# A convolution chain with a position term: the term only in the columns it changes, behind the first tap, and a constant per channel elsewhere

## The chip, the cores and the metric

The kernel runs on the 8 cores of one Trainium2 chip, one image on each; the cores exchange nothing. The metric is the device time in microseconds of the slowest core. A page of the profile shows one execution on that core.

## The reference

The input has 8 images of 16 channels and 512 x 512 pixels, fp32. Three blocks follow each other, each with two 3x3 convolutions (16 to 16 channels, zero padding). A position term is added at the end, the same for every image:

```python
def block(x, w1, b1, w2, b2):            # three times
    return conv3x3(relu(conv3x3(x, w1) + b1), w2) + b2 + x

idx = arange(512)
rel = tril(idx[:, None] - idx[None, :])              # row minus column, 0 right of the diagonal
threshold = abs(L_multiplier * init_L)
pos = maximum(rel.max(axis=-1), threshold)[:, None]
nd = log(abs(c * rel) + 1) / (log(abs(c * pos) + 1) + 1e-6)
h = relu(nd[..., None] * W1[0] + b1)                 # 32 hidden values per pixel
out = x + (einsum('qkm,mh->qkh', h, W2) + b2).transpose(2, 0, 1)[None]
```

Right of the diagonal `rel` is 0, so `nd` is 0 and `h` is `relu(b1)` there: the term is one constant per channel.

## The kernel before

The six convolutions are numbered c = 0 to 5; the result of convolution c is level L = c + 1. An image is worked through in 32 steps k per convolution. A step covers 16 rows of the image as four tiles f = 0 to 3 of 32 partitions (two image rows by 16 channels), in two strips h. TensorE is used as eight independent pieces of 64 x 32. For each f and h a matmul multiplies a weight block of 64 x 32 with 64 partitions of image rows over up to 512 columns, and adds into one of three pairs of PSUM banks (`sums(j)`, `j` the number of the step in the whole order; bank pairs are used in turn, `wait_banks`). fp32 matmuls appear in the trace as two instructions each.

The rows that a tile of four needs lie in two SBUF tiles: `near(L, k)` and `far(L, k)`. Half of the f tiles read near (t = 0), the other half far (t = 1). For a convolution with odd c a step is three taps (column shifts 0, 1, 2), each of eight matmuls; for c = 0, 2 and 4 (`SHARED`) most steps are taken over 256 even and 256 odd columns with a shared product in bank 6, five groups of eight 256-column matmuls.

The order of all 192 steps is written out by hand as `JOBS`: a fill, a period "054321" of convolutions, and a drain that ends in "4345454555". TensorE walks this list. The other engines walk the same list in their own programs:

- ScalarE (`scalar`): reads the shared product (L592), makes the relu levels and their far copies (L600 to L612), makes the far tile of level 4 (L658), completes some far tiles (`hand_on`, L620), and computes the 32 hidden values of the position term by row groups (`hidden_rows`, L582) in the tile `hidden`, or, for every other step of the last ones, in the no longer used `near` tiles of level 0.
- VectorE (`vector`): adds the shared product (L710), makes the residual levels 2, 4 and 6 out of PSUM (`residual_level`, L741), far copies (L754), pair sums (L771), some completions of far tiles (L779).
- GpSimd: completes most far tiles, far(L, k) from near(L, k+1) (`hand_on`, L522), and makes pair sums (L512). So far(5, k) is whole only when convolution 4's step k+1 is made and copied.
- SyncE: issues loads, stores (L403) and the completions of the last far tiles (L336).

Level 5 has two near slots, five far slots. ScalarE's copy for level 4 waits until the store of the output five steps earlier has landed, as output rows are made in place in the far tiles of level 4.

In a step of convolution 5 TensorE runs, in this order: `wait_banks`; then `position(k, ...)`, which waits for the hidden rows of k (`hidden_made`), issues eight matmuls over all 512 columns with the weights `w2` (L416) as the start of the accumulation, and signals `hidden_read`; then the wait for near and, ahead of the t = 1 half of the first tap, the wait for far; then three taps (L488). The last step (k = 31) is cut into two parts of 256 columns (`PARTS`). VectorE then adds `final_bias` (convolution 5's bias plus b2) and the residual in one instruction per strip, 128 x 512 (L741), into the far tile of level 4, which is stored.

At the start VectorE copies first far tiles (L785) and computes `final_bias` (L791); TensorE first runs warming matmuls (L500) and then the first steps of convolution 0, in the order 0, 0, 0, 0, 1, 1.

## Time and profile before

| | |
|---|---|
| runs | 518.25, 519.07 (median) and 542.28 us |
| profiled execution | 523.03 us |
| its span on core 2, the slowest | 521.1 us |
| TensorE busy | 504.9 us, 97% |
| VectorE, ScalarE, GpSimd busy | 375.0, 375.2, 375.7 us, 72% each |
| HBM read and written | 35.15 and 18.16 MB, 102 GB/s over the span |

The span runs from the first to the last instruction on the core. In timeline rows the first number is the start in us, the second the length in us, and a bracket at the end gives the idle time of that engine ahead of the row with what ended it. The durations of matmuls overlap each other, since eight pieces of the array work at once: the distance between starts of groups, not the length of a row, is what a group costs.

### The profile page before, as it was taken

How to read it: one execution, taken by the hardware profiler on the slowest of the kernel's cores; microseconds unless marked ns; L12 is line 12 of the kernel's file. 1: busy time of each engine (PE TensorE's matmuls, PEld its weight loads, DVE VectorE, ACT ScalarE, POOL GpSimd, SP SyncE). 2: the span in 40 equal slices, each digit the busy share in tenths (PEclk: the TensorE clock that was granted, in tenths of full speed). 3: DMA queues.
4: the chain of work that ended last, by engine and by line, in shares of the span. 5: the costliest groups of instructions: out<-in, count | busy, mean ns of one | idle time of the engine just before them, and what ended most of it. 6: DMA issues, size and time to landing. Idle time of an engine off the chain costs nothing.

```text
span 521.1 us, 28114 instructions; the slowest of 8 cores (509.3 to 521.1 us)
## 1 busy us (share of the span) xinstructions
PE 504.9 (97%) x12688; PEld 340.5 (65%) x12688; DVE 375.0 (72%) x411; ACT 375.2 (72%) x450; POOL 375.7 (72%) x358
## 2 busy tenths in 40 slices
PE   8979999999999999999999999999999999999985
PEld 2445666776545576777677788767767457788643
DVE  3457595988768887888778888778888567864232
ACT  3756769776678777778777677777776785788792
POOL 2333878689776888888888988878898677776330
PEclk9999999999999999999999999999999999999999
DMA  8984632434324433333344334344321121112124
GB/s 216 250 242 106 180 105 83 144 122 120 107 92 146 145 125 114 136 127 95 133 145 144 100 135 129 88 133 145 103 56 54 43 64 44 45 63 65 44 102 144
DMA packets 20087, 60.36 MB, mean 116 GB/s; under 512 B 3616, under 2 KB 4384, under 8 KB 19968
## 3 DMA queue, kind: packets, MB, share of 16 engines
q1 hardware_dynamic: 19680, 58.10, 35.8%
q8 instruction: 100, 1.64, 1.3%
q10 hardware_dynamic: 288, 0.46, 0.4%
q14 instruction: 19, 0.16, 0.1%
HBM read 35.15 MB, written 18.16 MB: 102 GB/s over the span
## 4 chain that ended last, share of the span: by engine, by line
PE 88%; DVE 4%; issue 2%; DMA 2%; ACT 2%; POOL 1%; SPq 0%; DVEq 0%; ACTq 0%; POOLq 0%
PE ps L488 83%; PE ps L416 5%; DVE near L741 1%; DMA near<-x 1%; DMA out<-far 1%; ACT hidden L582 1%; DVE far L741 1%; DVE near L710 0%; DVE w L699 0%; ACT near L600 0%; ACT shared_sb L592 0%; DVE far L754 0%; POOL far L522 0%; DVE far L779 0%; POOL far L538 0%
## 5 line engine op out<-in xcount | busy, mean ns | idle before, releaser
L488 PE MATMUL ps<-near,w 64*32 64x512 f32 (+1 forms) x5432 | 463.3, 476 | 3.8 <-issue 3.8
L488 PE MATMUL ps<-far,w 64*32 64x512 f32 (+1 forms) x5432 | 464.0, 477 | 0.7 <-issue 0.4
L522 POOL COPY far<-near 32x1028 f32<-32x1028 f32 x285 | 310.0, 1088 | 114.1 <-ACT near L600 58.8
L488 PEld LDWEIGHTS ps<-near,w 64*32 64x32 f32 x5432 | 232.2, 106 | 80.5 <-issue 28.2
L488 PEld LDWEIGHTS ps<-far,w 64*32 64x32 f32 x5432 | 216.7, 105 | 69.7 <-issue 32.3
L600 ACT ACTIVATE near<-near 128x1024 f32<-128x1024 f32 x76 | 80.5, 1060 | 97.6 <-DVE near L710 95.3
L710 DVE TENSOR_TENSOR near<-ps,shared_sb 128x1024 f32<-128x1024 f32 x76 | 99.8, 1313 | 60.7 <-ACT shared_sb L592 50.4
L741 DVE SCALAR_TENSOR_TENSOR near<-ps,small_sb,far 128x512 f32<-128x512 f32 x128 | 91.2, 762 | 32.9 <-PE ps L488 32.7
L771 DVE TENSOR_REDUCE near_sums<-near 128x512 f32<-128x1024 f32 x77 | 96.5, 1254 | 5.9 <-DVE near L741 5.3
L610 ACT ACTIVATE far<-near 128x1024 f32<-128x1024 f32 x76 | 80.6, 1060 | 2.4
L582 ACT ACTIVATE hidden<-large_sb,small_sb 128x512 f32<-128x512 f32 (+56 forms) x116 | 69.6, 650 | 0.1
L512 POOL TENSOR_TENSOR far_sums<-far 128x512 f32<-128x512 f32 x56 | 61.4, 1096 | 8.5 <-DVE far L779 0.7
L488 PE MATMUL ps<-near_sums,w 64*32 64x256 f32 x608 | 53.5, 376 | 1.7 <-ACT shared_sb L592 1.6
L592 ACT ACTIVATE shared_sb<-ps,small_sb 128x512 f32<-128x512 f32 x76 | 51.0, 671 | 5.7 <-PE ps L488 5.7
L741 DVE SCALAR_TENSOR_TENSOR far<-ps,final_bias,far 128x512 f32<-128x512 f32 (+1 forms) x66 | 45.9, 749 | 12.5 <-PE ps L488 12.5
L488 PE MATMUL ps<-far_sums,w 64*32 64x256 f32 x608 | 54.5, 377 | 0.2 <-issue 0.2
L658 ACT ACTIVATE far<-near 128x1026 f32<-128x1026 f32 x32 | 33.6, 1051 | 8.7 <-DVE near L741 6.5
L416 PE MATMUL ps<-hidden,large_sb 64*32 64x512 f32 x464 | 35.6, 590 | 3.1 <-DVE far L741 1.6
L754 DVE COPY far<-near 128x1026 f32<-128x1026 f32 x32 | 31.3, 979 | 3.8
L605 ACT ACTIVATE near<-ps,small_sb 128x1024 f32<-128x1024 f32 x20 | 24.7, 1233 | 9.1 <-PE ps L488 6.2
L488 PEld LDWEIGHTS ps<-near_sums,w 64*32 64x32 f32 x608 | 25.5, 106 | 7.9 <-ACT shared_sb L592 3.3
L612 ACT ACTIVATE far<-ps,small_sb 128x1024 f32<-128x1024 f32 x20 | 24.4, 1221 | 0.0
(34 smaller groups left out, 106.7 us busy)
## 6 DMA issues: line engine op xcount, KB each, us to landing
out<-far SPq DMA_DIRECT2D x31, 514.0 KB, 4.7
near<-x SPq DMA_DIRECT2D x29, 514.0 KB, 5.6
far<-x SPq DMA_DIRECT2D x29, 514.0 KB, 4.6
far_sums<-near_sums SPq DMA_DIRECT2D x80, 64.0 KB, 2.4
near<-x SPq DMA_DIRECT2D x12, 128.5 KB, 5.3
far<-kept SPq DMA_DIRECT2D x10, 128.5 KB, 2.6
w<-weights SPq DMA_DIRECT2D x5, 192.0 KB, 7.7
kept<-near SPq DMA_DIRECT2D x14, 64.2 KB, 3.7
```

The lines of the kernel that those rows point to most:

```text
L416: mm = pe.matmul(to[quad(f), h, at:at + count], w2[half(h), :], rows(k)[half(h), f, at:at + count], start=True, stop=False)
L488: mm = pe.matmul(tile, w_sb[c][half(h), i, t, cut, :], src[half(h), f // 2, first:first + count], start=start and L < CONVS, stop=stop)
L512: return nc.gpsimd.tensor_tensor(to, both[:, :, 0, :], both[:, :, 1, :], ALU.add)
L522: nc.gpsimd.tensor_copy(out=far(L, k)[q, :, :], in_=near(L, k + 1)[q, :, :]).then_inc(quads_in(L, k), 16)
L582: nc.scalar.activation(rows(k)[:, f, 0:width], dist_sb[:, at:at + width], ACT.Relu, bias=b1, scale=row_sb[:, which:which + 1]).then_inc(hi ...
L592: nc.scalar.activation(shared_sb[:, n % 2, :, :], shared, ACT.Identity, bias=bias_sb[:, c:c + 1]).then_inc(shared_read, 1)
L600: nc.scalar.activation(to, to, ACT.Relu).then_inc(near_made[L], 1)
L610: nc.scalar.activation(far(L, k)[:, :, 1:COLS + 1], to, ACT.Copy).then_inc(far_made[L], 1)
L658: nc.scalar.activation(far(L, k)[:, :, 0:WIDTH - 1], near(L, k)[:, :, 0:WIDTH - 1], ACT.Copy).then_inc(far_made[L], 1)
L710: nc.vector.tensor_tensor(by_parity(L, k, near(L, k)), sums_by_parity(j, c, k), both, ALU.add).then_inc(added[c], 1)
L741: made = nc.vector.scalar_tensor_tensor(out=compact[:, strip, :, :] if last else to[:, strip, :, at], in0=sums_by_parity(j + part, c, k)[: ...
L771: return nc.vector.tensor_reduce(to, src.rearrange("p s o n -> p s n o"), mybir.AxisListType.X, ALU.add)
```

## The change

Step k of convolution 5 computes the position term only in columns below `reached(k)` = 388 + 4k. The rest of the columns lie right of the diagonal for all rows of the step and get the constant. The term's matmuls stand behind the first tap (both halves), which now starts the accumulation. The constant is W2 applied to relu(b1): VectorE makes `unreached` = max(b1, 0); ahead of the fourth step of the list TensorE multiplies it with `w2`, four matmuls of one column into bank 6; VectorE adds `final_bias` and keeps the sum in a second column. VectorE's residual addition of convolution 5 is cut in two per strip for k = 0 to 30: columns that the term reaches with the first bias, the others with the second; k = 31 stays whole. `w2` moves from the large table of constants to the small one, which is loaded at the start. Two waits for `constant_read` guard bank 6 and the new bias.

```diff
+CONSTANT_AT = 3
+POSITION_AFTER = 0
+def reached(k):
+    return COLS - P + 4 * (k + 1)
...
@@ position, in the program of TensorE
                         mm = pe.matmul(to[quad(f), h, at:at + count], w2[half(h), :], rows(k)[half(h), f, at:at + count],
-                                       start=True, stop=False)
+                                       start=False, stop=False)
+            def constant():
+                pe.wait_ge(unreached_made, 1)
+                for f in range(TILES):
+                    mm = pe.matmul(ps[quad(f), 2 * SUMS, 0:1], w2[half(0), :], unreached[half(0), :], start=True, stop=True)
+                mm.then_inc(constant_done, 1)
@@ conv, in the program of TensorE
                 wait_banks(j, c, k)
-                if L == CONVS:
-                    position(k, to, begin, end - begin)
...
-                                               start=start and L < CONVS, stop=stop)
+                                               start=start, stop=stop)
+                    if n == POSITION_AFTER and L == CONVS:
+                        position(k, to, begin, min(end, reached(k)) - begin)
...
             for j, (c, k) in enumerate(JOBS[:-1]):
+                if j == CONSTANT_AT:
+                    constant()
                 conv(j, c, k)
@@ residual_level, in the program of VectorE
+                    ends = reached(k) // 2 if L == CONVS else PLANE
                     for strip in range(2):
                         made = nc.vector.scalar_tensor_tensor(
-                            out=compact[:, strip, :, :] if last else to[:, strip, :, at], in0=sums_by_parity(j + part, c, k)[:, strip, :, at], scalar=bias,
-                            in1=old[:, strip, :, at], op0=ALU.add, op1=ALU.add)
+                            out=compact[:, strip, :, :] if last else to[:, strip, :, 0:ends], in0=sums_by_parity(j + part, c, k)[:, strip, :, at if last else slice(0, ends)], scalar=bias,
+                            in1=old[:, strip, :, at if last else slice(0, ends)], op0=ALU.add, op1=ALU.add)
+                        if ends < PLANE:
+                            made = nc.vector.scalar_tensor_tensor(
+                                out=to[:, strip, :, ends:PLANE], in0=sums_by_parity(j, c, k)[:, strip, :, ends:PLANE], scalar=final_bias[:, 1:2],
+                                in1=old[:, strip, :, ends:PLANE], op0=ALU.add, op1=ALU.add)
@@ start of the program of VectorE
-            nc.vector.tensor_tensor(final_bias[:, :], bias_sb[:, 5:6], out_bias, ALU.add).then_inc(final_bias_made, 1)
+            nc.vector.tensor_scalar(unreached[:, :], b1, 0.0, None, ALU.max).then_inc(unreached_made, 1)
+            nc.vector.tensor_tensor(final_bias[:, 0:1], bias_sb[:, 5:6], out_bias, ALU.add).then_inc(final_bias_made, 1)
...
             for j, (c, k) in enumerate(JOBS):
+                if j == CONSTANT_AT:
+                    dve.wait_ge(constant_done, 1)
+                    nc.vector.tensor_tensor(final_bias[:, 1:2], ps[:, 2 * SUMS, 0:1], final_bias[:, 0:1],
+                                            ALU.add).then_inc(constant_read, 1)
```

## Rows read from the trace of the kernel before

**Rows 1.** Table of cores: span and mean granted TensorE clock, core 2

```profile
core 2: 521.1 us, clock 0.999
```

**Rows 2.** The page: engines' busy time, and engines' shares of the chain

```profile
PE 504.9 (97%) x12688; PEld 340.5 (65%) x12688; DVE 375.0 (72%) x411; ACT 375.2 (72%) x450; POOL 375.7 (72%) x358
...
PE 88%; DVE 4%; issue 2%; DMA 2%; ACT 2%; POOL 1%; SPq 0%; DVEq 0%; ACTq 0%; POOLq 0%
```

**Rows 3.** The chain in order of time, steady stretch: start us, us, what

```profile
277.57 14.21 PE ps L488 x350
291.77 0.86 PE ps L416 x14
```

**Rows 4.** Timeline of PE, last step, first part: position term, then taps

```profile
512.19 0.67 PE L416 MATMUL ps<-near,large_sb 64*32 64x256 f32 x16
512.62 0.41 PE L488 MATMUL ps<-far,w 64*32 64x256 f32 x2
```

**Rows 5.** Timeline of PE, drain, steps 26, 28 and 30 of convolution 5

```profile
480.73 1.23 PE L416 MATMUL ps<-hidden,large_sb 64*32 64x512 f32 x15
...
481.95 0.63 PE L488 MATMUL ps<-far,w 64*32 64x512 f32 x4
...
497.44 1.09 PE L416 MATMUL ps<-hidden,large_sb 64*32 64x512 f32 x16 [1.52 <-issue]
498.30 0.62 PE L488 MATMUL ps<-far,w 64*32 64x512 f32 x2
...
508.75 1.09 PE L416 MATMUL ps<-hidden,large_sb 64*32 64x512 f32 x16 [1.61 <-DVE far L741]
```

**Rows 6.** Timeline of POOL, copies that complete far tiles, steady stretch and drain

```profile
301.45 3.22 POOL L522 COPY far<-near 32x1028 f32<-32x1028 f32 x3 [2.01 <-ACT near L600]
...
479.77 3.22 POOL L522 COPY far<-near 32x1028 f32<-32x1028 f32 x3 [0.44 <-POOL far_sums L512]
...
496.51 1.50 POOL L522 COPY far<-near 32x1028 f32<-32x1028 f32 x1 [5.28 <-ACT near L605]
...
506.27 1.50 POOL L522 COPY far<-near 32x1028 f32<-32x1028 f32 x1 [5.49 <-ACT near L605]
```

**Rows 7.** Timeline of ACT: hidden rows in the steady stretch, then the drain

```profile
311.93 0.97 ACT L582 ACTIVATE hidden<-large_sb,small_sb 128x192 f32<-128x192 f32 x2
...
492.78 1.06 ACT L658 ACTIVATE far<-near 128x1026 f32<-128x1026 f32 x1 [2.08 <-DMA out<-far]
...
496.20 1.15 ACT L612 ACTIVATE far<-ps,small_sb 128x1024 f32<-128x1024 f32 x1
...
507.12 1.49 ACT L582 ACTIVATE hidden<-large_sb,small_sb 128x508 f32<-128x508 f32 x2
```

**Rows 8.** DVE: groups by form (busy us, mean ns), then its timeline

```profile
L741 DVE SCALAR_TENSOR_TENSOR far<-ps,final_bias,far 128x512 f32<-128x512 f32 x62 | 44.2, 766 | 11.4 <-PE ps L488 11.3
...
L741 DVE SCALAR_TENSOR_TENSOR far<-ps,final_bias,far 128x256 f32<-128x256 f32 x4 | 1.8, 479 | 1.2 <-PE ps L488 1.2
...
12.91 0.88 DVE L791 TENSOR_TENSOR final_bias<-small_sb 128x1 f32<-128x1 f32 x1
...
313.60 1.28 DVE L710 TENSOR_TENSOR near<-ps,shared_sb 128x1024 f32<-128x1024 f32 x1 [1.28 <-ACT shared_sb L592]
...
484.99 1.34 DVE L710 TENSOR_TENSOR near<-ps,shared_sb 128x1024 f32<-128x1024 f32 x1 [4.17 <-PE ps L488]
```

**Rows 9.** The store: in the chain of the drain, and on the page (median)

```profile
487.60 5.02 DMA out<-far
...
out<-far SPq DMA_DIRECT2D x31, 514.0 KB, 4.7
```

**Rows 10.** The chain in order of time, start-up

```profile
11.30 10.62 PE ps L488 x176
...
21.94 1.42 DVE near L741 x2
...
34.40 2.62 issue
```

More of the change, by code:

```diff
@@ L132 @@
 TABLE = REACH + COLS
-SMALL = (("conv_bias", CONVS), ("w1", 1), ("b1", 1), ("out_bias", 1), ("scalars", 3))
-LARGE = (("row_index", TILES * STEPS), ("w2", Q), ("distance", TABLE))
+SMALL = (("conv_bias", CONVS), ("w1", 1), ("b1", 1), ("out_bias", 1), ("scalars", 3), ("w2", Q))
+LARGE = (("row_index", TILES * STEPS), ("distance", TABLE))
+CONSTANT_AT = 3
+POSITION_AFTER = 0
+def reached(k):
+    return COLS - P + 4 * (k + 1)
 def shared_hand(turn):
@@ L173, in conv_kernel @@
                 at += n
-        bias_sb, w1, b1, out_bias, scalars = (parts[n] for n, _ in SMALL)
-        row_sb, w2, dist_sb = (parts[n] for n, _ in LARGE)
+        bias_sb, w1, b1, out_bias, scalars, w2 = (parts[n] for n, _ in SMALL)
+        row_sb, dist_sb = (parts[n] for n, _ in LARGE)
         nears = [sb(f"near{L}", [P, NEAR[L], 2, WIDTH]) for L in range(CONVS)]
@@ L183, in conv_kernel @@
         magnitude = sb("magnitude", [P, 4])
-        final_bias = sb("final_bias", [P, 1])
+        final_bias = sb("final_bias", [P, 2])
+        unreached = sb("unreached", [P, 1])
         kept = [None] + [nc.dram_tensor(f"kept{L}", (2, Q, 2, WIDTH), F32, kind="Internal").ap() for L in range(1, CONVS)]
@@ L197, in conv_kernel @@
         prep_v, prep_a = sem("prep_v"), sem("prep_a")
-        final_bias_made = sem("final_bias_made")
+        final_bias_made, unreached_made = sem("final_bias_made"), sem("unreached_made")
+        constant_done, constant_read = sem("constant_done"), sem("constant_read")
         hidden_made, hidden_read = sem("hidden_made"), sem("hidden_read")
@@ L470, in conv @@
                                 pe.wait_ge(shared_read, SHARED_TURNS[c, k])
+                            elif t == 0:
+                                pe.wait_ge(constant_read, 1)
                             if t == 0:
@@ L729, in residual_level @@
                     dve.wait_ge(conv_done[4], k + 1)
+                    if k == 0:
+                        dve.wait_ge(constant_read, 1)
                 old = by_parity(L - 2, k, far(L - 2, k))
```

## The prediction

> **What bounds the kernel now.** I first read the table of cores: the slowest core gives the time, here core 2 with 521.1 us at a granted clock of 0.999 [rows 1]. So TensorE ran at its upper level (2.4 GHz) throughout, and the clock is no part of this case. The profiled execution took 523.03 us, its span 521.1, so 1.9 us lie around the span; the median of the runs is 519.07, 4 us lower. Then the page: TensorE is busy for 97% of the span and holds 88% of the chain that ended last [rows 2]. A busy TensorE could still be a waiting one, so I checked it in the middle of the chain: between two position terms stand 14.21 us of taps (six convolution steps), then 0.86 us of position term, together a period of 15.07 us without a gap [rows 3]. There a microsecond of matmuls taken away is a microsecond won. It is otherwise in the last 45 us, where the schedule runs out of other levels' steps: TensorE idles 1.52 us before one convolution-5 step and 1.61 us before another [rows 5], and what those waits hang on decides what the second part of the change is worth.
>
> **Removed: columns of the position term.** Eight matmuls over 512 columns take 0.86 us [rows 3]; over 256 columns, in the two parts of the last step, 512.19 to 512.62, that is 0.43 us [rows 4]. The two points lie on a line through zero: 1.67 ns a column. The widths become 388 + 4k, so step k loses 124 - 4k columns, none at k = 31. Over k = 0 to 30 that is 31 x 124 - 4 x 465 = 1984 columns, **3.31 us**; all but 60 of them (0.10 us) lie in k = 0 to 25, ahead of the drain: 3.21 us.
>
> **Moved: the position term goes behind the first tap.** Before, its wait for the hidden rows stood first, and the waits for the near and far tiles came 0.86 us later, covered by the eight matmuls. Now tile waits come first, and the wait for the hidden rows stands behind tap 0; queued behind each wait are all later matmuls. In the steady stretch neither is late: the copies that complete the far tile of the step at 306.46 are the first two of three that begin at 301.45, done at 303.6 [rows 6], and the rewriting of the hidden rows, which now may start some 0.86 us later, comes at 311.93, when the term at 306.48 is long over [rows 7]. Cost 0 there; without that slack of about 3 us it would be up to 0.86 us a step.
>
> In the drain I follow the end of each step against before, upstream gain left aside. Step 26: the far tile was completed by the first two of three GpSimd copies (3.22 us from 479.77), at 481.9; so the second half of the tap-0 matmuls starts at 481.95 in both kernels [rows 5, 6], but now the position term (492 columns, 0.82 us) comes after it, not before: **+0.82**. VectorE's next addition waits for the end of this step (4.17 us of idle at 484.99), then adds the residual, its store takes 5.02 us, and ScalarE's copy waits 2.08 us for that store [rows 7, 8, 9]; with the split addition (below, +0.37) ScalarE's row comes 1.19 later. Its copy of 496.20 ends at 497.35, which frees the banks for step 28 at 497.44; now 498.63. Step 28: its far tile needs a GpSimd copy of 1.50 us from 496.51 [rows 6], now ready at 499.20; until now the position term covered that (taps at 498.30). First tap of the second half at 499.25, the term (0.83) behind it: taps 1 and 2 begin at 500.94 where they began at 499.16: **+1.78**. Step 29 follows TensorE's own queue: 499.16 + 1.71 for two taps + 2.57 for the step between make 503.44 before, 505.22 now. Step 30 began at 508.75, 0.14 us after ScalarE had finished its hidden rows (507.12 + 1.49 = 508.61) [rows 5, 7]: this is the one wait that the move can hide. The new start is 505.22 + 3.42 (four groups of 0.86) = 508.64, the far tile is there at 508.96 (the copy of 506.27, 1.50 us, plus 1.19) [rows 6], tap 0 ends at 509.86, the rows are ready at 509.80 and the term starts at 509.94; the term (508 columns, 0.85) and taps 1 and 2 (1.71) end at 512.5, where step 31 began at 512.19 [rows 4]: **+0.3**. So the idle time in front of step 30 pays back nearly what steps 26 and 28 lose. Bounds: +1.8 if nothing is paid back, -1.6 if the idle time goes and steps 26 and 28 turn out to be late for nobody. I take +0.3, as it comes from walking the rows.
>
> **Added: a second VectorE instruction per strip.** The residual addition of 512 elements costs 44.2 / 62 = 0.713 us, of 256 elements 1.8 / 4 = 0.45 us [rows 8]: 1.03 ns an element and 0.19 us an instruction. Elements stay, two instructions come on top: 0.37 us a step, 31 steps. The Trainium skill, "VectorE: DVE Perf Modes", section "The TRN2 errata", has a fixed 120 cycles for an operation that reads PSUM, which would be an estimated 0.125 us an instruction and 0.25 us a step; the row is higher and stands in the sum. In the steady stretch VectorE idles 1.28 us right after this addition, until ScalarE's shared term is there [rows 8], so 0.37 us vanish in it: 0. If that idle time is gone, the next addition is late by 0.37. In the drain it is counted above.
>
> **Added: the constant.** VectorE's small operation joins the one at 12.91 [rows 8], done by 14 us, before TensorE comes to its fourth step near 16 us (two steps of 2.57 after 11.30 [rows 10]); VectorE's later read falls before 21.94, where VectorE starts the moment TensorE lets it [rows 10], so it had been waiting; 0. TensorE gets four matmuls of one column. Upper bound: 16 instructions of 256 columns take 0.43 us [rows 4]; lower bound 0. The trace has no such narrow one; per tile two weight loads of about 0.1 us are left without a matmul to hide behind, so I take **+0.2**. The Trainium skill, "TensorE: Matmul & The Clock Gate", section "Back-to-back issue gap", gives about 60 cycles for 1 to 64 columns, an estimated 0.2 us for eight in a row; the sum would be the same. The step lies on the chain, but behind it comes a stall of 2.62 us for which the profile names no cause [rows 10]; it can take the 0.2 in, or come out 2 us different by itself. The small transfer grows by 32 columns, the large one loses them; nobody is seen waiting for the small one. 0.
>
> **Sum.** -3.21 (steady) + 0.2 (constant) + 0.3 (drain, its 0.10 included) = -2.7 us: 523.03 becomes 520.3 for the profiled execution, and the median 519.07 becomes **516.4**.
>
> **Rivals.** (1) It ends above before: the position term was cover, and the drain loses it for good. Place: steps 26 to 30, whose far tiles come from copies made in the last moment. Price: up to 0.86 us at each of five, 4.3 us, and twice 0.37 for the split additions in the chain, against 3.3 - 0.2: +1.9, **521.0 us**. It decides once the drain loses over 3 us; my walk finds 1.8 before the pay-back, since the tiles of steps 27 and 29 are there in time. (2) The drain wins: the stall before step 30 goes and the delays of steps 26 and 28 reach no one, -3.2 + 0.2 - 1.6: **514.5 us**. For it: the path to step 28 leads through one store of 5.02 us, and the median of its kind is 4.7 [rows 9]. Against: VectorE's wait at 484.99 ends with step 26. (3) The split addition is late in the steady stretch: 31 x 0.37 = 11.5 us more, -2.7 + 11.5 = +8.8, **527.9 us**; from the point where VectorE's idle time before the next shared addition falls under 0.37 us. The row has 1.28. (4) The change does not shorten what it says: narrower groups are held by weight loads and take 0.86 us as ever; then -2.7 + 3.2, **519.6 us**. Against it, 256-column groups take just half.
>
> **How the numbers follow.** Forecast 0.60, rival 1 0.13, rival 2 0.13, rival 3 0.03, rival 4 0.05, and 0.06 for something else such as start-up stalls. The range goes from 513.2, rival 2 and a microsecond of the spread that fast executions of this kernel show (518.25 to 523.03), to 520.9, which takes in rival 4 and nearly rival 1. About 2% (10 us) is what a measurement of this kernel tells from no change; only rival 3 comes near it: faster by over 2% 0.01, within 2% 0.97, slower 0.02.
>
> **What would show it.** Right: chain period near k = 10 of about 14.93 us (84 columns, 0.14 less); the drain's step 26 with the second half of tap 0 after 1.2 us of waiting and the position matmuls behind; no idle in front of step 30, or under 0.5 us; VectorE's residual group 0.37 us a step longer, its wait for the shared term shorter by as much. Wrong: TensorE idle before position terms in the middle, a period that does not shorten, or a changed stall near 34 us larger than the whole gain.

## The result, and the profile after

The changed kernel takes **517.91 us** (median of 20 runs) against 519.95 us of the kernel before (20 runs in the same session). The ratio is 0.9961 with a 95% interval of 0.9943 to 0.9978: 2.0 us faster, between 1.1 and 3.0. The forecast was a gain of 2.7 us to 516.4 us, the range 513.2 to 520.9. All ratios, and the medians of the experiments, leave out executions in which one die of the chip ran at a lower clock than the other.

The profiled execution of the changed kernel took 518.15 us, its span 516.2 us. The table of cores, one of the eight and the slowest:

```profile
core 2: 513.6 us, clock 0.999
core 3: 516.2 us, clock 0.996
```

Core 2 took 521.1 us before [rows 1], at the same clock. That is 7.5 us, though the kernel gained only 2: single spans of this kernel differ by several us from core to core (511.4 to 516.2 here, 509.3 to 521.1 before), so no difference of two spans is read below. Instead I cut each core's record at the starts of the steps and take the median of the eight cores.

The page (engines' busy time, then groups with busy us, mean ns and idle time) answers [rows 2] and [rows 8]:

```profile
PE 503.9 (98%) x12696; PEld 323.6 (63%) x12696; DVE 380.2 (74%) x475; ACT 375.0 (73%) x450; POOL 374.6 (73%) x358
...
L766 DVE SCALAR_TENSOR_TENSOR far<-ps,final_bias,far 128x256 f32<-128x256 f32 (+31 forms) x66 | 45.0, 687 | 11.5 <-PE ps L506 11.4
L427 PE MATMUL ps<-hidden,small_sb 64*32 64x388 f32 (+28 forms) x464 | 31.0, 533 | 0.0
```

Eight more instructions on TensorE are the constant's four matmuls. VectorE has 64 more (two for the constant, 62 second pieces) and is 5.2 us busier. The position term now has 29 forms, one for each width.

**In the steady stretch the columns went as forecast, but not all of their time was won.** PE's timeline on core 2, from one position term to the next (start us, length us):

```profile
244.17 0.95 PE L427 MATMUL ps<-hidden,small_sb 64*32 64x428 f32 x16
...
259.09 0.96 PE L427 MATMUL ps<-hidden,small_sb 64*32 64x432 f32 x16
...
274.02 0.98 PE L427 MATMUL ps<-hidden,small_sb 64*32 64x436 f32 x16
```

The distances are 14.92 and 14.93 us, where they were 15.07 [rows 3]; the forecast said about 14.93 near k = 10. Every step of convolution 5 up to 24 got shorter by (124 - 4k) x 1.67 ns, within 0.01 us: 3.43 us before, now 3.23 (k = 0), 3.29 (k = 10), 3.36 (k = 20), 3.39 (k = 24). TensorE has no idle time before a position term.

The stretch as a whole did not follow. From the start of step 0 to the start of step 25 the median core took 368.84 us before and takes 366.64 now, 2.2 us less, where 1900 columns x 1.67 ns are 3.17 us. The profiles of all runs below say the same: the four with full width up to step 24 (before, e6, e1, e7) have 368.8 to 369.5 us, the ten with narrow steps 366.4 to 367.1, and the means are 2.4 us apart. What is missing lies in three places. From step 2 to 3 both groups take 18.55 us in the mean, though 0.19 should have gone; from 4 to 5 the time rose from 15.18 to 15.39; from 20 to 21 from 15.95 to 16.06. In the first of them TensorE idles for ScalarE's shared product ahead of convolution 4's step 5, and the idle time takes what the columns gave: 0.99 us before and 1.26 in the changed kernel, median of the cores. PE on core 2, before and changed:

```profile
140.48 0.42 PE L488 MATMUL ps<-near_sums,w 64*32 64x256 f32 x4 [1.01 <-ACT shared_sb L592]
...
139.11 0.42 PE L506 MATMUL ps<-near_sums,w 64*32 64x256 f32 x4 [1.15 <-ACT shared_sb L614]
```

What takes the time from step 4 to 5 and from 20 to 21 no run shows.

**In the drain** the second half of step 26's first tap waits, and the position term (L427) comes behind it, as forecast. PE on core 2, the counterpart of [rows 5]:

```profile
474.94 1.04 PE L506 MATMUL ps<-near,w 64*32 64x512 f32 x8
476.16 0.63 PE L506 MATMUL ps<-far,w 64*32 64x512 f32 x4 [0.19 <-POOL far L544]
476.21 0.64 PE L427 MATMUL ps<-hidden,small_sb 64*32 64x492 f32 x4
476.62 0.61 PE L506 MATMUL ps<-far,w 64*32 64x512 f32 x4
...
491.25 1.06 PE L506 MATMUL ps<-near,w 64*32 64x512 f32 x8 [0.30 <-issue]
491.76 0.63 PE L506 MATMUL ps<-far,w 64*32 64x512 f32 x4
...
501.47 0.65 PE L506 MATMUL ps<-near,w 64*32 64x512 f32 x4
501.63 0.61 PE L506 MATMUL ps<-far,w 64*32 64x512 f32 x4
501.98 1.12 PE L427 MATMUL ps<-hidden,small_sb 64*32 64x508 f32 x16
```

The reader is to see three things. Step 26's near half starts at 474.94 and the far half only 1.22 us later, the 1.2 us of waiting that the forecast named. Step 28 (491.25) has its far half after 0.5 us. And the 1.61 us of idle time in front of step 30 [rows 5] is gone: its taps follow at 501.47 without a bracket and the term at 501.98, while ScalarE makes its hidden rows from 500.42, in the next fence. ACT, then POOL, same core, against [rows 6, 7]:

```profile
486.36 1.06 ACT L680 ACTIVATE far<-near 128x1026 f32<-128x1026 f32 x1 [0.59 <-DMA out<-far]
...
500.42 1.49 ACT L604 ACTIVATE hidden<-large_sb,small_sb 128x508 f32<-128x508 f32 x2
```

```profile
473.98 3.22 POOL L544 COPY far<-near 32x1028 f32<-32x1028 f32 x3 [0.44 <-POOL far_sums L534]
...
490.20 1.50 POOL L544 COPY far<-near 32x1028 f32<-32x1028 f32 x1 [3.63 <-ACT near L627]
...
499.55 1.50 POOL L544 COPY far<-near 32x1028 f32<-32x1028 f32 x1 [4.87 <-ACT near L627]
```

The hidden rows end at 501.91 and the term starts at 501.98: the wait is now hidden behind tap 0. ScalarE's wait for the store, 2.08 us on this core before [rows 7], is 0.59 us.

The whole by stretches, medians of the eight cores in us. "25 to 26" means from the start of convolution 5's step 25 to the start of its step 26; other steps lie between. The sum adds the medians of all single steps from the start of step 25 to the end of the last matmul, the tail runs from there to the end of the span. The medians of that whole stretch are less steady than this sum: 49.8 us before and 49.7 changed, in the second profiles 49.1 and 50.1. Ratios are to the kernel before in runs of the same session. 27 to 28, not in the table, is between 6.0 and 7.0 in all but e8 (8.80).

| kernel | 10 to 20 | 25 to 26 | 26 to 27 | 28 to 29 | 29 to 30 | 30 to 31 | sum | tail | ratio (95%) |
|---|---|---|---|---|---|---|---|---|---|
| before | 151.02 | 15.54 | 8.95 | 6.02 | 4.89 | 3.43 | 49.30 | 4.18 | |
| before again (e6) | 150.94 | 15.53 | 8.99 | 6.02 | 5.06 | 3.43 | 49.25 | 4.46 | |
| changed | 149.67 | 16.16 | 9.65 | 6.42 | 3.42 | 3.54 | 49.71 | 4.77 | 0.9961 (0.9943 to 0.9978) |
| changed again (e12) | 149.59 | 16.25 | 9.66 | 6.47 | 3.42 | 3.56 | 50.05 | 5.51 | 0.9964 (0.9935 to 0.9993) |
| move only (e1) | 150.95 | 15.70 | 9.69 | 6.49 | 3.44 | 3.55 | 49.47 | 4.80 | 1.0001 (0.9976 to 1.0025) |
| no split (e4) | 149.58 | 15.65 | 9.67 | 6.44 | 3.42 | 3.53 | 49.13 | 5.49 | 0.9955 (0.9927 to 0.9982) |
| mixed (e3) | 149.77 | 15.53 | 8.97 | 6.02 | 3.47 | 3.92 | 48.35 | 5.02 | 0.9925 (0.9895 to 0.9956) |
| mixed, constant later (e5) | 149.58 | 15.54 | 8.83 | 6.02 | 3.47 | 3.93 | 48.28 | 4.79 | 0.9931 (0.9899 to 0.9964) |
| step 30 alone (e7) | 151.24 | 15.51 | 8.96 | 6.02 | 3.47 | 3.92 | 47.97 | 4.86 | one run |
| mixed, two copies moved (e8) | 149.71 | 15.53 | 9.09 | 6.02 | 3.44 | 3.47 | 50.03 | 6.09 | 0.9965 (0.9935 to 0.9994) |
| mixed, no store 29 (e9) | 150.07 | 15.52 | 8.92 | 6.02 | 3.47 | 4.13 | 48.30 | 4.63 | one run |
| mixed, one copy moved (e10) | 149.62 | 15.52 | 8.96 | 6.02 | 3.44 | 3.47 | 47.64 | 4.48 | 0.9928 (0.9893 to 0.9963) |
| the same again (e13) | 149.60 | 15.51 | 8.89 | 6.02 | 3.44 | 3.47 | 47.74 | 5.63 | 0.9921 (0.9891 to 0.995) |
| e10, late far copy (e11) | 149.56 | 15.53 | 8.96 | 6.07 | 3.43 | 3.81 | 47.54 | 4.63 | 0.994 (0.9914 to 0.9966) |

The drain is the surprise. From step 26 on the sum is about what it was (33.76 and, in e6, 33.72 us before; 33.55 and, in e12, 33.79 changed). Its loss, 0.62 us, is between the starts of steps 25 and 26, a stretch that the forecast had left out of the drain.

### The profile page after: what moved, and what is told of

It reads as the page before. It is cut to its first block and busy times, and to the rows that moved or that the text cites. A ratio compares the mean times of both kernels' runs of the same rounds, so it can differ in the third digit from the quotient of the medians.

```text
span 516.2 us, 28196 instructions; the slowest of 8 cores (511.4 to 516.2 us)
## 1 busy us (share of the span) xinstructions
PE 503.9 (98%) x12696; PEld 323.6 (63%) x12696; DVE 380.2 (74%) x475; ACT 375.0 (73%) x450; POOL 374.6 (73%) x358
## 5 line engine op out<-in xcount | busy, mean ns | idle before, releaser
L506 PE MATMUL ps<-far,w 64*32 64x512 f32 (+1 forms) x5432 | 458.5, 478 | 2.7 <-issue 2.3
L506 PEld LDWEIGHTS ps<-near,w 64*32 64x32 f32 x5432 | 226.0, 106 | 90.2 <-issue 59.9
L506 PEld LDWEIGHTS ps<-far,w 64*32 64x32 f32 x5432 | 210.2, 106 | 70.4 <-issue 51.3
L732 DVE TENSOR_TENSOR near<-ps,shared_sb 128x1024 f32<-128x1024 f32 x76 | 99.8, 1313 | 61.4 <-ACT shared_sb L614 51.8
L766 DVE SCALAR_TENSOR_TENSOR far<-ps,final_bias,far 128x256 f32<-128x256 f32 (+31 forms) x66 | 45.0, 687 | 11.5 <-PE ps L506 11.4
L506 PE MATMUL ps<-near_sums,w 64*32 64x256 f32 x608 | 50.3, 376 | 2.1 <-ACT shared_sb L614 1.7
L506 PE MATMUL ps<-far_sums,w 64*32 64x256 f32 x608 | 50.5, 376 | 0.0
L783 DVE COPY far<-near 128x1026 f32<-128x1026 f32 x32 | 30.2, 944 | 3.9
L427 PE MATMUL ps<-hidden,small_sb 64*32 64x388 f32 (+28 forms) x464 | 31.0, 533 | 0.0
```

Source lines behind the costliest of these rows:

```text
L427: mm = pe.matmul(to[quad(f), h, at:at + count], w2[half(h), :], rows(k)[half(h), f, at:at + count], start=False, stop=False)
L506: mm = pe.matmul(tile, w_sb[c][half(h), i, t, cut, :], src[half(h), f // 2, first:first + count], start=start, stop=stop)
L732: nc.vector.tensor_tensor(by_parity(L, k, near(L, k)), sums_by_parity(j, c, k), both, ALU.add).then_inc(added[c], 1)
L766: made = nc.vector.scalar_tensor_tensor(out=compact[:, strip, :, :] if last else to[:, strip, :, 0:ends], in0=sums_by_parity(j + part, c, ...
```

## The experiments

### The position term only moved (e1)

The kernel before, with the term behind the first tap, over 512 columns and without constant or split.

```diff
-                if L == CONVS:
-                    position(k, to, begin, end - begin)
...
-                                               start=start and L < CONVS, stop=stop)
+                                               start=start, stop=stop)
+                    if n == 0 and L == CONVS:
+                        position(k, to, begin, end - begin)
```

> The kernel before with the move alone: the position term keeps its 512 columns and stands behind the first tap; one residual instruction per strip, no constant. Theory (my walk through the drain): convolution 5's steps up to 24 stay at 3.43 us each, step 25 takes some 3.6 and step 26 some 4.2 us (3.43 and 3.55 before, median of the cores), step 28's start comes later, the idle time in front of step 30 is gone (step 29 takes 3.4 instead of 4.9); from the start of step 25 to TensorE's last matmul 49.3 to 49.7 us against 49.3: ratio to before 0.999 to 1.001. Rival 'the move wins': steps 25 to 28 are late for nobody, 1.5 us less, ratio 0.997. Rival 'cover lost': over 3 us more, ratio above 1.005.

Measured: 523.08 us against 522.28, ratio 1.0001. Steps 10 to 20 take 150.95 us against 151.02, so the move costs nothing in the steady stretch. In the drain, 26 to 27 is 0.74 us longer, 28 to 29 0.47, and 29 to 30 1.45 shorter: a redistribution with nothing left over that a run could show. PE's timeline on core 2 shows that a term of full width gets its old distance of 15.06 us:

```profile
276.00 1.22 PE L416 MATMUL ps<-hidden,large_sb 64*32 64x512 f32 x16
...
291.06 1.23 PE L416 MATMUL ps<-hidden,large_sb 64*32 64x512 f32 x16
```

### The addition not split (e4)

The changed kernel with one addition per strip and one bias: the constant is left out of the columns right of the diagonal.

```diff
-                    ends = reached(k) // 2 if L == CONVS else PLANE
+                    ends = PLANE
```

> The changed kernel without the second VectorE instruction per strip: the residual addition of convolution 5 is one instruction over all columns with the first bias, so the constant is missing in the columns that the term does not reach; the constant is computed all the same. Theory: the split costs VectorE about 0.37 us a step, and in the steady stretch nobody waits for it; only in the drain 0.2 to 0.4 us come back (the store that ScalarE waits for, the stores at the end): ratio to before 0.9955, 0 to 0.4 us under the changed kernel. Rival 'the split is late': up to 11.5 us come back, ratio below 0.985.

Measured: 520.95 us against 522.28, ratio 0.9955. The ratio can't be told from that of the changed kernel. The stretches can: step 25 itself takes 3.40 us where the changed kernel takes 3.61, 25 to 26 is 15.65 us instead of 16.16, the sum 49.13 instead of 49.71. The other stretches of the drain stay. So does the way from step 0 to step 25, 366.64 us in both: up to there no loss by the split shows. So **0.5 us of the 0.62 us lost between steps 25 and 26 is the split**, the rest the move (e1 has 0.16 there).

How: VectorE on core 2, before, has its addition of convolution 5's step 24 and then the next level's addition (L710), and GpSimd completes the far tile for step 25:

```profile
458.95 1.41 DVE L741 SCALAR_TENSOR_TENSOR far<-ps,final_bias,far 128x512 f32<-128x512 f32 x2
460.53 1.25 DVE L710 TENSOR_TENSOR near<-ps,shared_sb 128x1024 f32<-128x1024 f32 x1 [0.17 <-PE ps L488]
```

```profile
463.09 3.23 POOL L522 COPY far<-near 32x1028 f32<-32x1028 f32 x3 [0.93 <-ACT near L600]
```

The idle time behind the residual addition is 0.17 us here, where the row that I had priced the split by has 1.28 [rows 8]. The first two of three copies end at 465.24, and step 25 starts at 465.22: no slack at all. In the changed kernel, DVE and then ACT and POOL:

```profile
453.13 0.72 DVE L766 SCALAR_TENSOR_TENSOR far<-ps,final_bias,far 128x484 f32<-128x484 f32 x1
453.76 0.25 DVE L770 SCALAR_TENSOR_TENSOR far<-ps,final_bias,far 128x28 f32<-128x28 f32 x1
453.91 0.72 DVE L766 SCALAR_TENSOR_TENSOR far<-ps,final_bias,far 128x484 f32<-128x484 f32 x1
454.54 0.25 DVE L770 SCALAR_TENSOR_TENSOR far<-ps,final_bias,far 128x28 f32<-128x28 f32 x1
454.69 1.25 DVE L732 TENSOR_TENSOR near<-ps,shared_sb 128x1024 f32<-128x1024 f32 x1
```

```profile
455.98 1.06 ACT L622 ACTIVATE near<-near 128x1024 f32<-128x1024 f32 x1 [0.93 <-DVE near L732]
```

```profile
457.25 3.22 POOL L544 COPY far<-near 32x1028 f32<-32x1028 f32 x3 [0.93 <-ACT near L622]
```

L732 has no bracket: VectorE was never idle and is now what the chain waits for. Each engine starts when the one before it is done, and two copies end at 459.40.

The pieces of step 24 are not the delay by themselves: from the start of step 24's addition to the start of the next level's addition are 1.58 us before (458.95 to 460.53) and 1.56 now (453.13 to 454.69). The addition starts late. It stood 6.27 us ahead of step 25's start and now stands 5.65 ahead. VectorE has work waiting here (neither row has a bracket), so what steps 22 and 23 add to its queue is still there at step 24. In the medians of the cores the distance from the residual addition to VectorE's next instruction grew by 0.25 us at step 22, by 0.25 at 23 and by 0.08 at 24. VectorE's idle time between the starts of steps 24 and 25 fell from 1.79 us (e6: 1.71, e4: 1.73) to 0.82 (e12: 0.86), and step 24's addition starts 1.78 us (e12: 1.71) after TensorE has gone on to the next step, where it was 1.11 (e6: 1.07, e4: 1.16). PE, same core:

```profile
458.56 1.27 PE L506 MATMUL ps<-near,w 64*32 64x256 f32 x12
459.43 0.63 PE L506 MATMUL ps<-far,w 64*32 64x512 f32 x4
459.64 0.60 PE L427 MATMUL ps<-hidden,small_sb 64*32 64x488 f32 x4
```

The far half starts at 459.43, 0.03 us after the copies. On the near side step 25 had begun 0.65 us earlier, at 458.78, inside the 458.56 group. Before, the position term, 0.86 us, stood in that place.

### Both orders, each where it pays (e3), and the constant later (e5)

The term stands first, at full width and with a whole addition, for k = 25 to 29, and behind the first tap for the others (at full width for 30).

```diff
+FIRST = (25, 26, 27, 28, 29)
...
-    return COLS - P + 4 * (k + 1)
+    return COLS if k >= FIRST[0] else COLS - P + 4 * (k + 1)
...
                 wait_banks(j, c, k)
+                if L == CONVS and k in FIRST:
+                    position(k, to, begin, end - begin)
...
-                    if n == POSITION_AFTER and L == CONVS:
+                    if n == POSITION_AFTER and L == CONVS and k not in FIRST:
```

e5 is e3 with the constant's matmuls ahead of the eleventh step:

```diff
-CONSTANT_AT = 3
+CONSTANT_AT = 10
```

> The changed kernel for steps 0 to 24; steps 25 to 29 have the position term first and over all 512 columns, as before, where it covers the copy of the far tile; steps 30 and 31 have it behind the first tap over all columns; no second residual instruction from 25 on. Theory: steps 25, 26 and 28 lose nothing (3.43, 3.55, 3.43 us), and the idle time in front of step 30 still goes, less what the hidden rows still hold back: drain about 0.9 us shorter than before and 1.3 us shorter than the changed kernel's; with 3.17 us of columns and 0.2 for the constant 3.8 us under before, ratio 0.9927. Rival: step 30 is held by something else (its far tile, the stores at the end) and the total is that of the changed kernel, ratio 0.996.

> The same as e3_mixed, but the constant is computed ahead of the eleventh step of the list, behind the stall near 34 us, not ahead of the fourth. Theory: the fourth step takes 2.57 us again instead of 2.8; at its new place the constant costs 0.1 to 0.3 us, partly in front of a wait for convolution 1's tiles: ratio 0.992 to 0.993, not to be told from e3_mixed by the time. Rival: the constant ahead of the fourth step delays the start-up chain by more than itself: then 0.5 us or more under e3_mixed.

Measured: e3 518.98 us, ratio 0.9925; e5 519.22 us, 0.9931 (before: 522.28). Steps 25 to 29 are back at the values of before (15.53, 8.97, 6.02), and the idle time in front of step 30 stays away. The sum is 48.35 us, 1.4 shorter than the changed kernel's. Step 30 itself rose to 3.92 us, though.

The constant costs less than the forecast's 0.2 us. From the start of the list's third step to the start of its sixth, around the place of the constant, are 7.73 us before (e6 too), 7.76 in the changed kernel (e12 too), 7.80 in e3; the fourth step alone takes 2.57, 2.60, 2.61 and, in e5, 2.58 us. Such differences are too small for the runs, and the ratios of e3 and e5 do not decide between the theory and its rival. PE's timeline of the changed kernel, core 3, shows it:

```profile
15.89 0.61 PE L506 MATMUL ps<-far,w 64*32 64x512 f32 x4
16.04 0.22 PE L435 MATMUL ps<-unreached,small_sb 64*32 64x1 f32 x4
16.16 0.63 PE L506 MATMUL ps<-near,w 64*32 64x512 f32 x4
16.31 0.61 PE L506 MATMUL ps<-far,w 64*32 64x512 f32 x4
```

Near groups follow each other at 0.43 us (the last stood at 15.61, so the next place is 16.04). The four one-column matmuls take that place and push the near group to 16.16, 0.12 us late; the far groups, past the four instructions around 16.74, are 0.03 us late (17.20 on this core for 17.17). The stall near 34 us [rows 10] can't be used for anything: in the changed kernel it is between 3.4 and 8.4 us, with a median of 5.14 against 5.50 before, and differs as much in kernels that don't touch it.

### Step 30 alone (e7), and the kernel before again (e6)

```diff
-                if L == CONVS:
+                if L == CONVS and k != 30:
                     position(k, to, begin, end - begin)
...
+                    if n == 0 and L == CONVS and k == 30:
+                        position(k, to, begin, end - begin)
```

> The kernel before with one step changed: in step 30 of convolution 5 the position term stands behind the first tap, all columns. Theory: the idle time in front of step 30 (step 29 takes 4.9 us, median of the cores) falls to nothing (3.4 to 3.5), step 30 takes 3.9 instead of 3.4, since its term still waits for the hidden rows: 0.9 to 1.0 us less up to the last matmul. With 'stores close together' the tail grows from 4.2 to about 4.8 us; with 'spread' it is that of the kernel before in the same session. Rival to the move: step 30 is held by its far tile and takes 4.4 us or more.

> The kernel before once more, for a second profile: it shows how far the stretches of the chain differ from one profiled execution to the next. What counts is the time from TensorE's last matmul to the end of the span, median of the eight cores: 4.2 us in the first profile, 4.8 in the changed kernel's, 4.8 to 5.5 in the others without idle time in front of step 30. Theory 'stores close together': the store of step 29 starts when step 30's does not have an idle time ahead of it, the last four stores overlap, and before's tail stays at 4.0 to 4.3 us. Rival 'spread': it comes out at 4.6 or more here.

Measured, in one run each: 519.99 us (e7) and 522.36 us (e6). e7 has 29 to 30 at 3.47 us where e6 has 5.06, and 30 to 31 at 3.92 where e6 has 3.43; all other steps of convolution 5 from 25 on are equal. The one moved term is worth 1.1 us, and this alone is the drain's pay-back. e6 also measures how far medians of stretches repeat: 0.1 us in the steady stretch, 0.25 before step 28, 0.28 in the tail. Later pairs of the same kernel differ more in the tail: 0.74 (changed and e12) and 1.15 us (e10 and e13).

### Without the store of step 29 (e9)

The tail grew by 0.6 us in the changed kernel, which the forecast had not named. One reason could be that the stores of the last steps now stand closer together: the store of step 29 was issued 6.79 us before the last matmul, and is now issued 5.14 us before it. e9 is e3 with the rows of step 29 not stored.

```diff
-                if L == CONVS and k < STEPS - 1:
+                if L == CONVS and k < STEPS - 1 and k != 29:
```

> The mixed kernel without the store of output step 29, so that rows of that step are missing in the output. With 'stores close together' the tail after the last matmul falls from 5.0 us (median of the cores) to 4.2 or less, since step 30's store and the last two then run without it. Rival: the tail stays at 4.6 to 5.4, and the stores of the last step alone set it.

Measured: tail 4.63 us (the whole 521.38, one run). Had the crowding been the cause, the tail should be at 4.2 or below. It is 0.4 under e3, but e6, the kernel before with its idle time, has 4.46, and one kernel's tail moves by up to 1.15 us from profile to profile. The theory has nothing for it, and a single profile can't refute it; what moves the tail between 4.2 and 6.1 us stays open.

### ScalarE's copies given to VectorE (e8, e10)

Why does step 30 take 3.92 us in e3? ACT and PE on core 5 of e3:

```profile
493.90 1.06 ACT L646 ACTIVATE far<-near 32x1028 f32<-32x1028 f32 x1
...
498.40 1.49 ACT L608 ACTIVATE hidden<-large_sb,small_sb 128x508 f32<-128x508 f32 x2
```

```profile
499.94 1.08 PE L429 MATMUL ps<-hidden,small_sb 64*32 64x512 f32 x16
```

The hidden rows end at 499.89, the term starts at 499.94: they are late even behind a tap, and a far copy (L646) stands ahead of them in ScalarE's queue. e8 gives two such copies, after convolution 4's steps 28 and 30, to VectorE, which idles more there; e10 only the second.

```diff
@@ HANDS, the list of 'ACT' (e10; e8 takes out (4, 28) as well)
-(4, 23), (4, 28), (4, 30))
+(4, 23), (4, 28))
@@ HANDS, the list of 'DVE'
-(4, 29), (4, 31))
+(4, 29), (4, 30), (4, 31))
```

> The mixed kernel, and two of the copies that complete far tiles of level 5 (for steps 27 and 29) go from ScalarE to VectorE, which is idle there. Theory: ScalarE's hidden rows for step 30 come 1.06 us earlier, so step 30 takes 3.4 to 3.5 us instead of 3.9; the stall in front of step 28 falls by up to 1 us on cores where ScalarE does not wait for the store: ratio to before 0.990 to 0.992. Rival: step 30's far tile or the stores take the place of the hidden rows, and the ratio stays at 0.9925.

Measured: 522.53 us against 522.99, ratio 0.9965. **My theory missed.** Step 30 went to 3.47 us as expected, but the step of convolution 4 in front of step 28 grew by 2 us to 5.35. DVE, SP and ACT on core 0 of e8:

```profile
486.27 0.69 DVE L812 COPY far<-near 32x1028 f32<-32x1028 f32 x1 [1.22 <-ACT near L626]
486.99 1.41 DVE L770 SCALAR_TENSOR_TENSOR far<-ps,final_bias,far 128x512 f32<-128x512 f32 x2
```

```profile
488.42 0.36 SPq L416 DMA_DIRECT2D out<-far  x1
```

```profile
492.50 1.06 ACT L684 ACTIVATE far<-near 128x1026 f32<-128x1026 f32 x1 [4.30 <-DMA out<-far]
```

VectorE's queue is in order. The copy waits 1.22 us for ScalarE's near tile, and step 26's residual addition stands behind it; its store is issued after it, and ScalarE's copy for level 4 then waits 4.30 us for that store. An idle engine was not a free one: its idle time was the wait ahead of work that was urgent.

> The mixed kernel with one copy moved, the one that completes step 29's far tile, from ScalarE to VectorE; the one for step 27 stays with ScalarE. Theory: what made e8 slow in front of step 28 was that VectorE waited for ScalarE's near tile before it came to step 26's residual addition, so that addition, its store and ScalarE's copy behind the store were late by 2 us; with that copy back in place, convolution 4's step 30 takes 3.1 to 3.6 us (5.35 in e8), and step 30 of convolution 5 keeps e8's 3.47 us instead of 3.92: ratio to before 0.990 to 0.992. Rival: the stall in front of step 28 has another cause, and stays above 4.5 us.

Measured: 516.77 us against 519.85, ratio 0.9928. Sum 47.64 us, 1.7 shorter than before. Step 30 takes 3.47 us (e3: 3.92). ACT and PE on core 5:

```profile
493.47 1.24 ACT L631 ACTIVATE near<-ps,small_sb 128x1024 f32<-128x1024 f32 x1 [0.90 <-PE ps L510]
...
495.69 1.67 ACT L608 ACTIVATE hidden<-large_sb,small_sb 128x508 f32<-128x508 f32 x2
```

```profile
497.42 1.10 PE L429 MATMUL ps<-hidden,small_sb 64*32 64x512 f32 x16
```

Without the copy ScalarE is ahead: it waits for TensorE (0.90) in front of the relu. The hidden rows are done at 497.36 and the term starts at 497.42.

### The last far copy later (e11)

e10, and ScalarE's far copy for level 4's last step made behind the relu level of convolution 4's step 29, so that its wait for the store holds up nothing.

```diff
-                if c + 1 in ACT_FAR:
+                if c + 1 in ACT_FAR and k < STEPS - 1:
+                    far_level4(c + 1, k)
+                if (c, k) == (4, 29):
+                    far_level4(4, STEPS - 1)
```

> e10, and ScalarE's far copy of level 4's last step, which waits until the store of output step 26 has landed, stands behind the relu of convolution 4's step 29 instead of in front of hidden rows and relu. Theory: the stall in front of convolution 5's step 28 hangs on that store through ScalarE's queue (the walk of the prediction); with nothing queued behind that wait, convolution 4's step 30 takes 2.6 to 2.8 us instead of 3.4, and up to 0.8 us go from the drain if ScalarE's later work does not take it back: ratio 0.988 to 0.991. Rival: the stall is bound by something else (the near tile, the banks), and stays at 3.1 to 3.6 us.

Measured: 516.89 us, ratio 0.994. The stall in front of step 28 is gone (convolution 4's step there is 2.59 us, before 3.35), but step 30 takes 3.81 us again. The row behind it, ACT on core 5:

```profile
486.97 1.02 ACT L662 ACTIVATE far<-near 128x1026 f32<-128x1026 f32 x1
...
494.74 1.47 ACT L631 ACTIVATE near<-ps,small_sb 128x1024 f32<-128x1024 f32 x1 [1.06 <-PE ps L510]
...
497.05 1.82 ACT L608 ACTIVATE hidden<-large_sb,small_sb 128x508 f32<-128x508 f32 x2
```

The copy (L662) no longer waits. But the hidden rows stand behind a relu that TensorE itself paces, and end at 498.87, while step 30 began at 497.69: TensorE was faster, they were not. Against e10 0.5 us are won there (3.11 to 2.59) and 0.34 given back at step 30; e11 can't be told from e10 by its runs.

### The changed kernel and e10 on one chip (e12, e13)

> The changed kernel itself once more, beside the best of the mixed ones on the same chip, and a second profile of it. Theory: ratio to before 0.995 to 0.997 as at first; from the start of step 25 to the last matmul 49.5 to 49.9 us (median of the cores), step 25 again takes over 3.5 us and step 26 4.2; the tail behind the last matmul again 4.6 us or more (4.2 and 4.5 in the two profiles of the kernel before). Rival: the first profile's step 25 or its tail was chance, and they come out as in the kernel before.

> The mixed kernel with step 29's copy on VectorE once more, beside the changed kernel on the same chip. Theory: the last matmul comes 2.0 us earlier than in the changed kernel as counted from step 25 (47.6 against 49.7 us), so its ratio to before lies 0.003 to 0.004 under that of the changed kernel. Rival: the two ratios are equal, and what the drain gains is lost in the tail or at the start.

Measured: changed 521.94 us, e13 519.57 us, before 523.33 us; ratios 0.9964 and 0.9921. They differ by 0.0043, 2.2 us, and their sums by 2.3 us (50.05 and 47.74). The intervals overlap a little, so the runs alone would be weak; that the difference is as large as that of the sums, and was expected from them, carries it. e13 is the best version found, by its ratio 4.1 us under the kernel before.

## Why the prediction came out as it did

The predicted -2.7 us was measured as -2.0 (-3.0 to -1.1). The number held, but not by its steps: two were false (what a microsecond of matmuls wins, and the split being hidden), the tail was missing, and the costs of the split and of the constant were missized.

- **Columns of the term: the price held, the sum of -3.21 us did not.** A column is 1.67 ns in every step up to 24. From step 10 to 20 the fastest core of each kernel went from 150.59 to 149.50 us, 1.09, where 660 columns x 1.67 ns make 1.10. Rival 4 (nothing shortened) falls. But the step "There a microsecond of matmuls taken away is a microsecond won" rested on one period, and failed in three: from step 0 to 25 only 2.2 us were won (2.4 over all profiles) of 3.17. Where TensorE waits for ScalarE's shared product, from step 2 to 3, narrower terms lengthen the wait.
- **The move, 0 in the steady stretch: held** (e1: 150.95 against 151.02).
- **The constant, +0.2: measured 0.03 to 0.12.** The list's third to fifth step take 0.03 us more, the first near group behind the constant comes 0.12 late. The forecast had quoted the Trainium skill, "TensorE: Matmul & The Clock Gate", section "Back-to-back issue gap", with about 60 cycles for so narrow a matmul; the estimate from it, 0.2 us, is above what this trace shows too.
- **The split, 0.37 us a step: measured 0.25.** From the start of the first piece to the end of the fourth are 1.66 us (453.13 to 454.79), whole additions took 1.41. The 0.19 us an instruction had come from a line through two row lengths, and lengths of rows that follow each other overlap: the 128x28 piece is 0.25 us long, but the next piece starts after 0.15. The Trainium skill, "VectorE: DVE Perf Modes", section "The TRN2 errata", has 120 cycles for an operation out of PSUM, an estimated 0.25 us for two; the trace agrees.
- **"The split is hidden, 0, outside the drain": failed, for step 25.** The forecast took one row with 1.28 us of idle time as the whole steady stretch. Behind the additions of steps 22 and 23 VectorE has no idle time that takes the pieces in, and they pile up: step 24's addition starts 0.6 us later than before as counted from TensorE's steps. The chain DVE, ACT, POOL to step 25's far tile had no slack, and the term, which had covered its last part, now stands behind it: +0.62 us between steps 25 and 26, of which e4 gives 0.5 to the split. The walk of the drain had begun one step too late. For the same reason rival 1's mechanism (cover lost) was true at steps 25, 26 and 28, but at 0.6 + 0.7 + 0.4 us it stayed under the 3 us from which it decides. Rival 2 (the delays reach no one) falls by the same three losses, though its pay-back came. Rival 3 (late everywhere) falls: steps 0 to 24 show nothing.
- **The walk from step 26 on, +0.3: measured -0.2, in the second profiles +0.1.** Step 26: +0.82 forecast, +0.70 measured. In front of step 28: a further +0.37 forecast, +0.04 measured (27 to 28: 6.78 to 6.82 us) and +0.44 in the second profiles (6.53 to 6.97), so this term is neither shown nor refuted. The path through the store was read on core 2, where ScalarE waited 2.08 us [rows 7]. Step 28: +0.59 forecast, +0.40 measured. The pay-back in front of step 30, 1.5 us: measured 1.47, less 0.11 in step 30. e7 shows that this pay-back comes from moving one term.
- **The tail, +0.6: not forecast, and open.** Every kernel without the idle time before step 30 has some 4.5 us or more here, but the repeat of the kernel before has 4.46, and the changed kernel has 0.7 more in e12 than in its first profile.

Sum: -2.2 (steps 0 to 25) + 0.05 (constant) + 0.4 (drain from step 25) + 0.6 (tail) = -1.2 us, where the runs give -2.0 (-3.0 to -1.1). The 0.8 us between them are not accounted for: these are medians of cores and the time is that of the slowest core, the start-up stretch varies by several us from core to core, and the tail by one. That the forecast of -2.7 came as near as it did is partly luck: it had a microsecond too much gain ahead of the drain.

In the drain the errors cancelled: too much lost behind step 26, nothing lost at step 25. The forecast for it, +0.3, and the measured +0.4 (+0.8 in the second profiles) agree by that, and not by the walk.

## What to carry to other kernels

Work that stands ahead of a wait is cover. Before it is moved, list for every step how long before its use each tile is ready: here the slack was 3 us in the middle, 0 at step 25, negative at step 26, and one sample did not tell. One period of a busy engine does not tell either what shorter work on it wins: where it waits for another engine once in several periods, that wait can grow by what was saved. A term needs no single place: first where the tile is late (25 to 29), behind the first tap where the term's own input is late (30) was worth twice the gain of the change: by the ratios 4.1 against 1.9 us in the same session, with a copy moved (e13). An idle engine with an in-order queue takes over a copy for free only if that copy's input is there before the next urgent work.

## What the hardware showed that was not expected

- Each fp32 matmul is two rows in the trace, and the second row starts behind first rows of later matmuls. In step 26 of the changed kernel the position term's first rows start at 476.21, the second rows of the far half, which is ahead of it in the program, at 476.62. The Trainium skill, "TensorE: Matmul & The Clock Gate", section "Part 3: Packing small matmuls", has matmuls start and end in program order; here the first rows keep it (step 25, taps 1 and 2: near 460.46, far 461.13, near 461.32, far 461.99), the second rows do not. This may be why step 26 lost 0.70 us and not the 0.82 that its term takes; it was not tested.
- Four fp32 matmuls of a single column in 64 x 32 pieces, put into a full stream, hold up the near groups behind them by 0.12 us and the far groups by 0.03 us.
